# Cross attention: the context's inverse deviation moves from keys and values to the context columns

### What is the reference?

```python
def _ln(x, g, b):
    m = x.mean(-1, keepdims=True)
    v = ((x - m) ** 2).mean(-1, keepdims=True)
    return (x - m) / jnp.sqrt(v + EPS) * g + b
xn = _ln(x, g_x, b_x)                 # x: the context, 16 x 512 x 512
ln = _ln(latents, g_l, b_l)
q = ln @ w_q
kv_in = jnp.concatenate([xn, ln], axis=1)
k, v = jnp.split(kv_in @ w_kv, 2, axis=-1)
...
attn = jax.nn.softmax(sim, axis=-1)
```

### Which lines change?

The columns of the context are multiplied by the row of factors in place, on VectorE, ahead of their split. Keys and values then leave PSUM without a factor: keys are split straight from PSUM, and `k_full` is out of use. The statistics of batch b+1 are taken in slots 0 and 1 (two steps and three) instead of 0 to 4, the power and the store of the factors move from slot 4 to slot 2, the spread from slot 5 to slot 3. The scaling of the columns of batch b+1 stands in slots 3 to 6 of batch b, early in VectorE's slot; that of the keys stood in slots 0 to 3, late in it.

```diff
             def scores(b, n):
-                on.wait_ge(k_split, C * b + n + 1)
+                on.wait_ge(drained[took["k", b, n][0]], took["k", b, n][1])
 # vector
-            def scale_k(b, n):
-                idx, bank = C * b + n, taken(("k", b, n))
+            def scale_z(b, c):
+                on.wait_ge(ctx_t_landed, 16 * (b + 1))
                 on.wait_ge(rstd_row_landed, 16 * (b + 1))
-                on.wait_ge(w_folded, 2 * C)
-                if idx >= 2:
-                    on.wait_ge(k_split, idx - 1)
-                e.tensor_tensor(k_full[n % 2][:, :], psum[:, bank, :], rstd_row[:, :], ALU.mult).then_inc(drained[bank])
+                e.tensor_tensor(ctx_t[:, c, :], ctx_t[:, c, :], rstd_row[:, :], ALU.mult).then_inc(z_scaled)

             def lo_of_k(b, n):
-                split_lo(k_full[n % 2][:, :], k_hi[:, n, context_keys], k_lo[:, n, context_keys], k_hi_done, C * b + n + 1, k_split)
+                bank, nth = took["k", b, n]
+                split_lo(psum[:, bank, :], k_hi[:, n, context_keys], k_lo[:, n, context_keys], k_hi_done, C * b + n + 1, drained[bank])
...
             for n in range(C):
+                scale_z(0, n)
+            for n in range(C):
                 lo_of_z(0, n)
...
+                    if nxt and 3 <= slot < 7:
+                        scale_z(b + 1, slot - 3)
                     jobs = WEIGHTS.get((b, slot), ())
...
-                    if slot < 5:
-                        advance(stats, 1)
+                    if slot < 2:
+                        advance(stats, 2 + slot)
...
-                    if cur and slot < 4:
-                        scale_k(b, slot)
 # scalar
             def hi_of_z(b, c):
-                on.wait_ge(ctx_t_landed, 16 * (b + 1))
+                on.wait_ge(z_scaled, C * b + c + 1)
...
             def hi_of_k(b, n):
-                bank, nth = took["k", b, n]
-                on.wait_ge(drained[bank], nth)
+                bank = taken(("k", b, n))
...
-                copy(k_hi[:, n, context_keys], k_full[n % 2][:, :], k_hi_done)
+                copy(k_hi[:, n, context_keys], psum[:, bank, :], k_hi_done)

             def copy_v(b, k):
-                on.wait_ge(b_rstd_ready, b + 1)
-                e.activation(v_sb[b % 2][:, k, :], psum[:, bank, :], ACT.Identity, scale=rstd_b[:, b % 2, k:k + 1]).then_inc(drained[bank])
+                copy(v_sb[b % 2][:, k, :], psum[:, bank, :], drained[bank])
...
-            for c in range(C):
-                hi_of_z(0, c)
             for n in range(C):
                 hi_of_latent_key(1, n)
             for c in range(C):
                 hi_of_folded(0, c)
+            for c in range(C):
+                hi_of_z(0, c)
 # gpsimd
-                    if b + 1 < NB and slot == 4:
+                    if b + 1 < NB and slot == 2:
                         power_batch(b + 1)
 # sync
             def spread_rstd(b):
                 if b:
-                    bank, nth = took["k", b - 1, C - 1]
-                    on.wait_ge(drained[bank], nth)
+                    on.wait_ge(z_scaled, C * b)
...
-                    if b + 1 < NB and slot == 4:
+                    if b + 1 < NB and slot == 2:
                         spill_rstd(b + 1)
-                    if b + 1 < NB and slot == 5:
+                    if b + 1 < NB and slot == 3:
                         spread_rstd(b + 1)
```

More of the change, by code:

```diff
@@ L401, in perceiver @@
         z_hi_done, z_split = sem("z_hi_done"), sem("z_split")
-        k_hi_done, k_split = sem("k_hi_done"), sem("k_split")
+        k_hi_done, z_scaled = sem("k_hi_done"), sem("z_scaled")
         scored, s_maxed, exped, row_inverted, p_normed, mask_ready = (
@@ L1092, in normal_y @@
                     taken(("yT", t - 2))
-                on.wait_ge(k_split, C * NB)
+                on.wait_ge(drained[took["k", NB - 1, C - 1][0]], took["k", NB - 1, C - 1][1])
                 normal(x3[:, t, :], y[t % 2][:, :], t, small_y, y_nth[t], y_normed)
@@ L1953, in power_batch @@
                 if b >= 2:
-                    bank, nth = took["v", b - 2, CS - 1]
-                    on.wait_ge(drained[bank], nth)
                     on.wait_ge(rstd_spilled, 16 * (b - 1))
@@ L1995, in pool_program @@
                             on.wait_ge(vl_spilled[h], 64)
+                        on.wait_ge(b_rstd_ready, 2)
                         zero_pack(e, 1)
```

### What did one profiled run look like?

The page is one execution under the profiler, slowest core; times in us unless marked ns, Lnnn a source line. Parts: engine busy times, 40 slices in busy tenths (PEclk is TensorE's granted clock), DMA queues, the critical chain, the costliest instruction groups (busy, mean ns, idle before and its releaser), DMA issues.

```text
span 976.9 us, 16674 instructions
## 1 busy us (share of the span) xinstructions
PE 947.9 (97%) x6400; PEld 777.5 (80%) x6400; DVE 769.0 (79%) x1647; ACT 438.6 (45%) x848; POOL 131.1 (13%) x145
## 2 busy tenths in 40 slices
PE   9999999999999999999999999999999999999997
PEld 7778787787887887887887878777676778888885
DVE  6546587799788888987987874668898688999984
ACT  4533663665465466546545654723333412222221
POOL 6420100101110110100111010023132100000000
PEclk9999999999999999999999999999999999999999
DMA  6687575856766685775668567081003940000000
GB/s 218 192 279 181 168 139 151 184 102 198 148 121 171 147 173 119 189 137 139 152 148 177 99 178 159 28 225 25 1 2 84 273 119 11 11 12 11 12 12 22
DMA packets 119451, 120.06 MB, mean 123 GB/s; under 512 B 47430, under 2 KB 88070, under 8 KB 117324
## 3 DMA queue, kind: packets, MB, share of 16 engines
q1 hardware_dynamic: 111980, 93.30, 36.1%
q0 software_dynamic: 6816, 24.64, 13.7%
q10 hardware_dynamic: 576, 1.05, 0.3%
HBM read 89.04 MB, written 29.93 MB: 122 GB/s over the span
## 4 chain that ended last, share of the span: by engine, by line
PE 42%; DVE 26%; DMA 15%; issue 8%; ACT 5%; SPq 3%; POOL 1%; DVEq 0%; ACTq 0%
PE ps_banks L147 10%; PE ps_banks L149 9%; PE ps_banks L148 9%; DMA scratch_rstd<-sb_rstd_b 9%; DVE sb_kfull L935 4%; DVE sb_kT_lo L906 3%; SPq L132 3%; PE ps_banks L685 3%; DVE sb_b_stats L867 3%; PE ps_banks L472 3%; PE ps_banks L754 2%; DMA sb_rstd_row<-scratch_rstd 2%; PE ps_banks L755 2%; PE ps_banks L756 2%; DVE sb_wq_big L1062 1%
## 5 line engine op out<-in xcount | busy, mean ns | idle before, releaser
L1468 ACT ACTIVATE sb_kT_hi<-sb_kfull 128x512 fp32r<-128x512 f32 x64 | 40.5, 632 | 160.2 <-DVE sb_kfull L935 160.2
L147 PE MATMUL ps_banks<-sb_zT_hi,sb_wkv_hi 128*128 128x512 f32 x256 | 104.6, 409 | 1.4 <-DVE sb_kfull L935 1.2
L149 PE MATMUL ps_banks<-sb_zT_hi,sb_wkv_lo 128*128 128x512 f32 x256 | 100.3, 392 | 0.0
L148 PE MATMUL ps_banks<-sb_wkv_lo,sb_zT_hi 128*128 128x512 f32 x256 | 100.3, 392 | 0.0
L147 PE MATMUL ps_banks<-sb_wkv_hi,sb_zT_hi 128*128 128x512 f32 x256 | 100.1, 391 | 0.0
L149 PE MATMUL ps_banks<-sb_wkv_hi,sb_zT_lo 128*128 128x512 f32 x256 | 100.1, 391 | 0.0
L148 PE MATMUL ps_banks<-sb_zT_lo,sb_wkv_hi 128*128 128x512 f32 x256 | 99.9, 390 | 0.0
L147 PE MATMUL ps_banks<-sb_wgu,sb_z_hi 128*128 128x512 f32 (+1 forms) x192 | 74.0, 385 | 0.0
L986 DVE CUSTOM_DVE_ANT_0 sb_probs<-ps_banks,sb_maskbias 128x576 f32<-128x576 f32 x64 | 48.1, 751 | 32.4 <-PE ps_banks L149 32.1
L148 PE MATMUL ps_banks<-sb_wgu,sb_z_hi 128*128 128x512 f32 (+1 forms) x192 | 72.1, 376 | 0.0
L149 PE MATMUL ps_banks<-sb_wgu,sb_z_lo 128*128 128x512 f32 (+1 forms) x192 | 72.0, 375 | 0.0
(11 more groups left out here) (269 smaller groups left out, 2425.6 us busy)
## 6 DMA issues: line engine op xcount, KB each, us to landing
sb_ctx<-in_ctx SPq DMA_DIRECT2D x16, 1024.0 KB
sb_ctxT<-in_ctx_t SPq DMA_DIRECT2D x16, 1024.0 KB, 8.4
scratch_wgu<-sb_w_both POOLq DMA_DIRECT2D x22, 512.0 KB
sb_wgu<-scratch_wgu SPq DMA_DIRECT2D x44, 256.0 KB, 5.2
sb_wdn<-scratch_wdn SPq DMA_DIRECT2D x8, 704.0 KB, 8.5
scratch_q<-sb_a_qk POOLq DMA_DIRECT2D x8, 512.0 KB, 6.5
sb_rstd_row<-scratch_rstd SPq DMA_DIRECT2D x16, 256.0 KB, 5.3
sb_qpack<-scratch_q SPq DMA_DIRECT2D x32, 128.0 KB, 8.4
```

The source lines that it names most:

```text
L147: e.matmul(o, wh, xh, start=i == 0, stop=False)
L148: e.matmul(o, wh, xl, start=False, stop=False)
L149: m = e.matmul(o, wl, xh, start=False, stop=i == n - 1)
L1468: e.activation(dst, src, ACT.Identity).then_inc(done)
```

### What were the times without the change?

| | before |
|---|---|
| time, median of 2 runs | 983.31 us (983.24 to 983.39) |
| the profiled execution: time / span | 978.66 us / 976.9 us |
| PE busy | 947.9 us (97%) |
| DVE busy | 769.0 us (79%) |
| ACT busy | 438.6 us (45%) |
| POOL busy | 131.1 us (13%) |
| granted TensorE clock | 0.998 |
| chain that ended last | PE 42%, DVE 26%, DMA 15% |
| of it the store of the factors (scratch_rstd<-sb_rstd_b) | 9% |
| of it the spread of the row (sb_rstd_row<-scratch_rstd) | 2% |
| spread of the row, issue to landing, median | 5.3 us |
| first spread issued at; first and last scaling of keys start at | 80.5 us; 91.5 and 607.8 us |
| scaling of a key tile (L935), mean | 681 ns, x64 |
| PE matmuls idle for DVE sb_kfull L935 | 1.2 us in all |

### What was predicted before the run?

TensorE hardly waits and VectorE, following it, has about 6 us free of a 33.6 us batch. Unabsorbed waits of 90 us, plus about 4 at the start, less some 7 given back, led to 1070 us, range 1010 to 1130.

### Faster or slower?

The kernel now needs 18.3% more time.

The changed kernel takes 1161.68 us (1158.7 to 1163.08) against 981.29 us before: ratio 1.1826, 95% interval 1.1802 to 1.1851, 180 us more. Times are medians of the executions in the fast state; one execution of a kernel further down, at a granted clock of 0.751, took 1171.97 us and is left out.

A forecast was written before the change was run, and what follows sets the result against it.

The forecast's parts named there:

- Main cause: In slot 3 VectorE reaches the first scaled column near 367 us, but the row of inverse deviations lands near 379.
- Length of the wait: VectorE stands 12 us for the row in each of 15 batches; store 8 us, power and issue 1.5, spread 4.5.
- Its 6 free us absorb half: In each batch VectorE's 6 free us take up half of its 12 us wait; 90 us are left over 15 batches.
- Start: At the kernel's start the columns of batch 0 need the row too, which adds about 4 us.
- Gains: Some 7 us are given back by the shorter key path and by batches without weight work.
- The way to no loss: Freed of the 1 MB load, the store lands in 4 us; free time takes the 7 us wait; kernel 985 us.

### Why was the prediction right in its direction and wrong in its size?

The prediction was 1070 us, range 1010 to 1130; measured were 1161.7 us, against 981.3 before. Direction and main cause were right; what failed is the amount of the wait that VectorE's free time was to take up.

**Main cause, right.** The loss is the wait for the row of inverse deviations. The prediction said that the row would reach VectorE too late, since its deadline moved from slot 0 of the next batch to slot 3 of the same one (a batch has eight slots) while the chain from statistics to row, over a store to memory and a spread back, stayed nearly as long. With that wait alone taken away (the columns scaled by the row of the batch before, all passes and transfers kept) the kernel took 1001.7 us: 160 of the 180 us are this wait. The other half of the change, the earlier statistics and store, is no part of it: alone, it made the kernel before 0.5% faster (975.2 against 979.3 us).

**Length of the wait, slightly short.** Forecast were 12 us in a batch: 1.5 for power and issue, 8 for the store and 4.5 for the spread, less 2 until the row is needed. The trace has 13.9 in the mean of batches 1 to 14. In one batch read in full, power and issue took 1.3, the store 9.6 and the spread 5.9 us. Without the 1 MB load ahead of it the store fell from 11.8 to 9.2 us in the mean, as most of its time is not queueing: its packets are through 1.3 us after its issue, and the spread that waits for it starts 8.3 us later.

**The step that failed: "Its 6 free us absorb half".** Each batch waited 13.9 us for the row, and only 2.7 of them were absorbed. So 11.2 us were paid in each of 14 batches, 157 us, and 3 more in batch 0, where 6 in 15 batches, 90 us, were forecast. With the spread issued without waiting for the store (1030.3 us) the waits were shorter and no more was absorbed: 2.2 us where a batch waited 3.1, and 2.7 where it waited 8.4.

The free time itself was counted well: in batches 1 to 14 of the kernel before VectorE is busy for 396.5 of 476.5 us, which leaves 5.7 in a batch. But more than half of it is no reserve. What gives way is VectorE's wait for TensorE. With no wait for the row VectorE waits 63.9 us for TensorE ahead of the row maxima; with the late row it still waits 29.0, and with the shorter waits 26.9. So 35 to 37 us were given up in 14 batches, 2.5 or 2.6 in each, which is nearly the amount absorbed. TensorE was busy for 97% of the span and could not make up a stand of its own. It has work for a few us after VectorE stops (in one batch VectorE stops at 372.3 us and TensorE at 380.4), and then it stands; when VectorE resumes, TensorE depends on its backlog.

This step alone would have left the forecast inside its range: with 2.7 us absorbed of a wait of 12 the sum is some 1120 us. With the longer wait as well it is some 1140 us, and the 22 us outside the wait come on top. Of the 70 us that the wait cost beyond the forecast, some 46 come from the absorption and 27 from the length of the wait (14 batches each; the forecast counted one batch more).

**The clock, not foreseen, and not needed.** After each stand the granted clock is 0.50 (1.2 of 2.4 GHz), and TensorE's busy time grew by 38 us. It would have been easy to book these 38 us as part of the loss. With dummy matmuls in the stands the clock was 0.993 and the time 1162.4 us, no less; behind a stand TensorE was then busy for only 9.16 of 12 us, and VectorE for 11.72. The Trainium skill, "TensorE: Matmul & The Clock Gate", section "Why this matters for your kernels", warns of gaps in TensorE's work because the clock drops behind them. The trace agrees on the drop; that it costs time does not hold here, as TensorE then had less to do than VectorE.

**Start, right in its own size but not complete.** Forecast were 4 us; TensorE waited 3.3 us for the columns of batch 0, and batch 0 begins 4.5 us later than before even where no row is late. Not foreseen was that batch 0 then takes 14.6 us longer, with a stand of TensorE of 11.8 us. VectorE waits there for the columns of batch 1, and with these loaded earlier for the stores of the latent values, which the later first row pushes back by 7 us. The earlier store of the factors also keeps SyncE from issuing the loads of the output weights; in the kernel before with the early statistics and store alone, TensorE stands for 12.1 us in batch 0 behind these loads. With these loads early, where the spread did not wait for the store, TensorE still stood for 12.9 us. Which of these transfers would have to move together for the stand to go was not tried.

**Gains, not seen.** Some 7 us were to come back through the shorter key path and light batches. Nothing shows them: instead of 1.2 us for the scaling of keys TensorE waited 14.0 us for the key split. Splitting the keys earlier eased these waits (5.2 us) and did not shorten the kernel beyond the uncertainty. With no row waited for, batches 1 to 14 took 481.7 us, against 476.5 before, and 462.1 with the early statistics alone. So the earlier statistics gave 14.4 us back in these batches, and the scaling of columns with the new key split took 19.6.

**The way to no loss** (a store of 4 us) did not come about: no store in batches 1 to 14 of the changed kernel took less than 8.4 us up to the issue of the spread. Nor was it a way to no loss. In the prediction's own terms it leaves a wait of 12 - 4 = 8 us, and not 7; and with the store off the chain altogether, and waits of 4.6 us in the mean, the kernel still took 1030.3 us, 5% more than before.

### What carries over to other kernels?

When a value comes from memory and back, count the slots between its last input and its first use, in us, against the measured length of the whole chain; moving the start by three slots and the use by five leaves more than two slots less. Charge a new wait against the free time of the loop that it stands in, not against that of the engine that waits: where the other engine of the loop is 97% busy, nearly all of a long wait is paid. The reserve is only the part of the idle time that is a wait for that other engine, and not all of it: 2.7 us in a batch here, where the busy shares gave 6. Look at batch 0 by itself: with the earlier statistics alone, a gain of 14 us in the later batches and a loss of 11 in batch 0 showed as one difference of 4. And before the slower clock behind a stand is booked as a loss, fill the stand with dummy work once.

### What did the runs show of the hardware?

- A store of 2 KB, 512 numbers of 4 bytes from 128 partitions, took 8.4 to 10.6 us from its issue to the issue of the spread that waits for it, in batches 1 to 14 of the changed kernel. The Trainium skill, "DMA: Bandwidth & Descriptors", section "Rules for kernel authors", says that a non-contiguous last dimension becomes one descriptor for each element. The trace agrees: it has 528 packets under 512 B for these 512 numbers. But in one batch they all lie between 372.5 and 373.0 us, and the spread was issued at 381.29; between 374 and 382 us the DMA engines were at 0.00 busy. The time is not in moving the packets as the trace shows them. Whether a store in longer pieces would be signalled sooner was not tried.
- The granted clock went to 0.50 in a stand of 10.87 us, and with the stand filled by 128-column matmuls whose results nobody reads it stayed at 1.00.
